# Queries spread by two products per group, part of the key work moved to GpSimd, and the bias product and the last norm rearranged

### What is the reference?

```python
a = ln(x)
q, k, v = (a @ W.T + b for W, b in ((Wq, bq), (Wk, bk), (Wv, bv)))    # each split into 16 heads of 8
q = q * cos + rotate_half(q) * sin
k = k * cos + rotate_half(k) * sin
attn = softmax(q @ k.T / sqrt(8) + causal)
x = x + ln((attn @ v) @ Wo.T + bo)
t = lambda y, w, s: (y @ w.T) * s                                     # ternary weights
h = silu(t(ln(x), w1, s1)) * t(ln(x), w2, s2)                         # 512 wide
h = gelu(t(gelu(t(h, h1, s1h)), h2, s2h))
x = x + ln(t(h, w3, s3))
```

### Which lines change?

- qspread: one selection matrix for each part and group instead of one for each part, group and head. Two products of 128 columns give a group in place of eight. The separation by heads moves to ScalarE: qset makes four copies for each group, each scaled per partition by a 0/1 column (heads). The selection matrices are filled by 3 copies instead of 12.
- kproj is split into two tasks of one product, each with its own bank, and kturn likewise.
- The key sums of chunks 1 to 3 and the low parts of chunks 2 and 3 move from VectorE to GpSimd. VectorE centres one tile of each chunk instead of two, ScalarE three.
- The tiles are normalised in place (XN goes). The transfers of key groups 1 and 2 go by halves, in alternation.
- The bias product of the output projection is a task of its own (bias) that needs no attention result. The copy of the second projection to SBUF goes.
- w3 is scaled in the planned order. The last product, norm and store are done for one half of the rows and then the other.
- The planner's estimates, slacks and priorities change, and BATCH (weighted sums in a row) is 6 instead of 7. The order of the units stays.

```diff
-SPREADS = [(1, 0, T // 2), (1, T // 2, T // 2), (2, 0, T), (3, 0, T)]
-VECTOR_TILES = 2
-VECTOR_LOWS = (0, 1, 2, 3)
-BATCH = 7
+SPREADS = [(1, 0, T // 2), (2, 0, T // 2), (1, T // 2, T // 2), (2, T // 2, T // 2), (3, 0, T)]
+VECTOR_TILES = 1
+VECTOR_LOWS = (0, 1)
+VECTOR_SUMS = (0,)
+BATCH = 6
...
-        add("dve", 0.6, 0.09, ("ksum", k), ("kturn", k))
+        add(*(("dve", 0.6, 0.09) if k in VECTOR_SUMS else ("pool", 1.2, 0.08)), ("ksum", k), ("kturn", k, 0), ("kturn", k, 1))
...
             stage = 0
         elif kind in ("max", "reduce"):
-            stage = 1.0 + 0.01 * key[1] if key[1] > 1 else 0.4
+            stage = 1.0 + 0.01 * key[1] if key[1] > 2 else 0.4
...
         elif kind in ("vproj", "vset") or kind in ("qspread", "qset") and key[1:] != (0, 0):
-            stage = 0.95
+            stage = 1.5
...
-            def kproj(k):
+            def kproj(k, a):
                 pe.wait_ge(xt_copied, nth("xt", k))
-                claim("kproj", k)
-                for a in range(2):
-                    last = nc.tensor.matmul(PS[:, bank("kproj", k) + a, :], const("wk")[:, a * C:(a + 1) * C], XT[:, chunk(k)],
-                                            start=True, stop=True)
-                last.then_inc(k_proj, 1)
+                claim("kproj", k, a)
+                nc.tensor.matmul(PS[:, bank("kproj", k, a), :], const("wk")[:, a * C:(a + 1) * C], XT[:, chunk(k)],
+                                 start=True, stop=True).then_inc(k_proj, 1)
...
             def qspread(j, n):
-                pe.wait_ge(selects_set, 4)
+                pe.wait_ge(selects_set, nth("selects", 1))
                 pe.wait_ge(q_split, nth("qturn", j))
                 claim("qspread", j, n)
                 for i in range(2):
-                    out = PS[:, bank("qspread", j, n) + i, :].rearrange("p (b h q) -> p h b q", h=HG, q=STEP)
-                    for head in range(HG):
-                        for part, q in enumerate((Qhigh, Qlow)):
-                            last = nc.tensor.matmul(out[:, head, :, :], qsel[:, part, 2 * n + i, head, :],
-                                                    q[:, j * P:(j + 1) * P].rearrange("p (b q) -> p b q", q=STEP),
-                                                    start=(part == 0), stop=(part == 1))
+                    for part, q in enumerate((Qhigh, Qlow)):
+                        last = nc.tensor.matmul(PS[:, bank("qspread", j, n), i * P:(i + 1) * P], qsel[:, part, 2 * n + i, :],
+                                                q[:, j * P:(j + 1) * P], start=(part == 0), stop=(part == 1))
                 last.then_inc(q_spread, 1)
...
                 for i in range(2):
-                    last = nc.scalar.activation(QB[:, 2 * n + i, mine, :, :].rearrange("p b h i -> p (b h i)"),
-                                                PS[:, bank("qspread", j, n) + i, :], ACT.Copy)
+                    tile = PS[:, bank("qspread", j, n), i * P:(i + 1) * P].rearrange("p (b q) -> p b q", q=STEP)
+                    for head in range(HG):
+                        last = nc.scalar.activation(QB[:, 2 * n + i, mine, head, :], tile, ACT.Copy,
+                                                    scale=const("heads")[:, head:head + 1])
                 last.then_inc(q_set, 1)
...
-            def proj(j):
-                claim("proj", j)
-                tile = PS[:, bank("proj", j), 0:C]
+            def bias(j):
+                claim("bias", j)
                 pe.wait_ge(tail_loaded, 48)
                 pe.wait_ge(ones_set, 1)
-                nc.tensor.matmul(tile, ones[:, :], bo[:, :], start=True, stop=False)
+                nc.tensor.matmul(PS[:, bank("bias", j), 0:C], ones[:, :], bo[:, :], start=True, stop=False)
+
+            def proj(j):
                 pe.wait_ge(a_biased, nth("abias", j))
-                nc.tensor.matmul(tile, aT[:, j, :], wo[:, :], start=False, stop=True).then_inc(projected_ready, 1)
+                nc.tensor.matmul(PS[:, bank("bias", j), 0:C], aT[:, j, :], wo[:, :], start=False,
+                                 stop=True).then_inc(projected_ready, 1)
...
-            for k in range(FT):
-                pe.wait_ge(g2_done, k + 1)
-                for j in range(OWN):
+            for j in range(OWN):
+                for k in range(FT):
+                    pe.wait_ge(g2_done, k + 1)
                     last = nc.tensor.matmul(PS[:, 4 + j, 0:C], hC[:, k, j * P:(j + 1) * P], w3[:, k, :],
                                             start=(k == 0), stop=(k == FT - 1))
-            last.then_inc(y2_ready, 1)
+                last.then_inc(y2_ready, 1)
...
+            def ksum(k):
+                pool.wait_ge(k_turned, max(nth("kturn", k, a) for a in range(2)))
+                nc.gpsimd.tensor_tensor(K1[:, chunk(k)], K1[:, chunk(k)], K2[:, chunk(k)], ALU.add).then_inc(k_summed[k], 1)
...
             def ln0(j):
                 dve.wait_ge(projected_ready, nth("proj", j))
-                if j:
-                    nc.vector.tensor_copy(yb[:, :], PS[:, bank("proj", j), 0:C]).then_inc(y_copied, 1)
-                    dve.wait_ge(y_copied, 1)
...
-            dve.wait_ge(y2_ready, 1)
-            y2 = [PS[:, 4 + j, 0:C] for j in range(OWN)]
-            norm_stats(y2, [4, 5], 2 * OWN + 1)
-            normed([yn[:, j, :] for j in range(OWN)], y2, [4, 5], 2 * OWN + 1).then_inc(y_normed, 1)
-            dve.wait_ge(y_normed, 1)
-            dve.wait_ge(x1_ready, OWN)
-            nc.vector.tensor_tensor(yn[:, :, :], x1[:, :, :], yn[:, :, :], ALU.add).then_inc(out_ready, 1)
+            def middle(j):
+                dve.wait_ge(y2_ready, j + 1)
+                norm_stats([PS[:, 4 + j, 0:C]], [4 + j], 2 * OWN + 1 + j)
+                nc.vector.tensor_scalar(yn[:, j, :], PS[:, 4 + j, 0:C], mv2[:, 4 + j, 0:1], None, ALU.subtract).then_inc(y_centred, 1)
+
+            def last_sum(j):
+                dve.wait_ge(y_rstd, 2 * OWN + 1 + j)
+                dve.wait_ge(y_centred, j + 1)
+                dve.wait_ge(x1_ready, OWN)
+                nc.vector.scalar_tensor_tensor(out=yn[:, j, :], in0=yn[:, j, :], scalar=rstd2[:, 4 + j:5 + j], in1=x1[:, j, :],
+                                               op0=ALU.mult, op1=ALU.add).then_inc(out_ready, 1)
+
+            middle(0)
+            last_sum(0)
+            middle(1)
+            last_sum(1)
```

More of the change, by code:

```diff
@@ L41 @@
 _at = 0
-for _name, _n in (("ident", P), ("wk", 2 * C), ("bk", 2), ("spare", 1), ("wq", 2 * C), ("wv", C), ("bq", 2),
+for _name, _n in (("ident", P), ("wk", 2 * C), ("bk", 2), ("spare", 1), ("heads", HG), ("wq", 2 * C), ("wv", C), ("bq", 2),
                   ("cosq", ROWS), ("sinq", ROWS), ("bv", 1), ("vmask", 1), ("scales", 4 * FT)):
@@ L120, in plan @@
         add("act", 0.48, 0.13, ("xt", k), ("turn", k))
-        add("pe", 1.75, 0.15, ("kproj", k), ("xt", k), banks=2)
-        add("dve", 1.33, 0.09, ("kturn", k), ("kproj", k), ("tables", k))
-        add("dve", 0.6, 0.09, ("ksum", k), ("kturn", k))
+        for a in range(2):
+            add("pe", 0.88, 0.15, ("kproj", k, a), ("xt", k), banks=1)
+            add("dve", 0.66, 0.09, ("kturn", k, a), ("kproj", k, a), ("tables", k))
+        add(*(("dve", 0.6, 0.09) if k in VECTOR_SUMS else ("pool", 1.2, 0.08)), ("ksum", k), ("kturn", k, 0), ("kturn", k, 1))
         add("act", 0.5, 0.13, ("khigh", k), ("ksum", k))
@@ L129, in plan @@
         add("act", 0.5 if k else 0.75, 0.13, ("vset", k), ("vproj", k))
-    for n in range(4):
+    for n in range(2):
         add("act", 0.75, 0.13, ("selects", n), ("keys", 0), ("zero", n > 0))
@@ L135, in plan @@
         for n in range(2):
-            add("pe", 1.8, 0.2, ("qspread", j, n), ("qturn", j), *[("selects", i) for i in (1, 2, 3)], banks=2)
-            add("act", 0.98, 0.13, ("qset", j, n), ("qspread", j, n))
+            add("pe", 0.45, 0.2, ("qspread", j, n), ("qturn", j), ("selects", 1), banks=1)
+            add("act", 1.5, 0.13, ("qset", j, n), ("qspread", j, n))
     for n, (g, at, size) in enumerate(SPREADS):
@@ L167, in plan @@
         add("dve", 0.2, 0.09, ("abias", j), ("aturn", j))
-        add("pe", 0.5, 0.2, ("proj", j), ("abias", j), banks=1)
-        add("dve", 1.0, 0.09, ("ln0", j), ("proj", j))
+        add("pe", 0.3, 0.2, ("bias", j), ("w3", 0), banks=1)
+        add("pe", 0.3, 0.2, ("proj", j), ("abias", j), ("bias", j))
+        add("dve", 0.75, 0.09, ("ln0", j), ("proj", j))
         add("pool", 0.6, 0.08, ("lroot", j, 0), ("ln0", j))
@@ L186, in plan @@
         elif kind in ("max", "reduce"):
-            stage = 1.0 + 0.01 * key[1] if key[1] > 1 else 0.4
+            stage = 1.0 + 0.01 * key[1] if key[1] > 2 else 0.4
         elif kind in ("st", "exp", "pv"):
             stage = {"st": 2.0, "exp": 2, "pv": 3}[kind]
-        elif kind in ("whigh", "wlow"):
+        elif kind in ("whigh", "wlow", "wscale"):
             stage = 9
+        elif kind == "bias":
+            stage = 5
         elif kind == "selects":
@@ L194, in plan @@
```

(53 more changed lines are left out.)

48 lines of the change are left out of this document (26 added, 22 removed).

### What did one profiled run look like?

One profiled execution on the slowest core, in us unless ns is written; L12 is line 12 of the kernel. 1 busy time (PEld: TensorE's weight loads), 2 busy tenths in 40 slices (PEclk: granted clock), 3 DMA queues, 4 the chain that ended last, 5 costly groups with the idle time before them and its releaser, 6 DMA issues.

```text
span 135.2 us, 3651 instructions; the slowest of 8 cores (131.5 to 135.2 us)
## 1 busy us (share of the span) xinstructions
PE 120.3 (89%) x1318; PEld 88.7 (66%) x1319; DVE 85.8 (63%) x254; ACT 79.0 (58%) x188; POOL 46.6 (34%) x103
## 2 busy tenths in 40 slices
PE   5966999999999998999799999999997697999930
PEld 2424576986886775766476777857775435999930
DVE  5747299979969699988969769501026654805032
ACT  7809267592189736764648767599696101847400
POOL 8703200200002421018996999421475151000020
PEclk9996899999999999999999999999999769999998
DMA  3999940500005799988400000000000000000001
GB/s 93 174 212 311 260 101 0 116 5 0 0 0 119 160 194 238 262 206 249 105 5 2 0 5 0 5 2 5 0 5 5 0 0 0 0 5 0 0 0 39
DMA packets 5314, 9.74 MB, mean 72 GB/s; under 512 B 561, under 2 KB 2098, under 8 KB 5106
## 3 DMA queue, kind: packets, MB, share of 16 engines
q1 hardware_dynamic: 5298, 9.52, 28.9%
HBM read 7.02 MB, written 0.13 MB: 53 GB/s over the span
## 4 chain that ended last, share of the span: by engine, by line
PE 64%; issue 18%; DMA 5%; DVE 5%; POOL 3%; ACT 2%; SPq 1%; POOLq 1%; ACTq 0%
PE PS L623 15%; PE PS L604 14%; PE PS L638 14%; PE PS L542 5%; DMA X<-in_x 5%; PE PS L584 4%; PE PS L561 3%; PE PS L535 2%; PE PS L552 2%; POOL rstd L878 2%; PE PS L572 1%; PE PS L612 1%; POOL w L887 1%; PE PS L660 1%; PE PS L645 1%
## 5 line engine op out<-in xcount | busy, mean ns | idle before, releaser
L786 ACT ACTIVATE PR<-PS 128x512 f32<-128x512 f32 (+3 forms) x96 | 38.3, 501 | 11.6 <-PE PS L623 11.0
L966 DVE TENSOR_REDUCE mpart<-PS 128x1 f32<-128x1024 f32 (+3 forms) x40 | 35.6, 900 | 5.6 <-PE PS L604 5.4
L851 POOL TENSOR_SCALAR_AFFINE_SELECT PR<-PR 128x64 f32<-128x64 f32 x64 | 15.3, 257 | 42.5 <-ACT PR L786 41.6
L623 PE MATMUL PS<-QB,KP 128*128 128x512 f32 (+3 forms) x96 | 25.8, 360 | 0.4 <-ACT PR L786 0.3
L604 PE MATMUL PS<-KP,QB 128*128 128x512 f32 (+1 forms) x80 | 24.9, 399 | 0.3
L638 PE MATMUL PS<-PR,V 128*9 128x128 f32 (+7 forms) x768 | 20.9, 242 | 1.1 <-issue 0.9
L623 PEld LDWEIGHTS PS<-QB,KP 128*128 128x128 f32 x96 | 16.2, 189 | 5.5 <-ACT PR L786 2.8
L638 PEld LDWEIGHTS PS<-PR,V 128*9 128x9 f32 x768 | 15.0, 90 | 7.1 <-issue 5.5
L604 PEld LDWEIGHTS PS<-KP,QB 128*128 128x128 f32 x80 | 13.0, 188 | 4.9 <-issue 3.0
L527 PE MATMUL PS<-warm 128*128 128x512 bf16 x42 | 12.6, 466 | 1.6 <-POOL warm L830 1.4
L973 DVE CUSTOM_DVE_ANT_0 junk<-PS,mask 128x256 bf16<-128x256 f32 x32 | 13.2, 416 | 0.0
(11 more groups left out here) (120 smaller groups left out, 199.1 us busy)
## 6 DMA issues: line engine op xcount, KB each, us to landing
h<-in_h SPq DMA_DIRECT2D x2, 1024.0 KB, 10.5
X<-in_x SPq DMA_DIRECT2D x4, 256.0 KB, 7.4
cos<-in_cos SPq DMA_DIRECT2D x4, 256.0 KB, 8.4
sin<-in_sin SPq DMA_DIRECT2D x4, 256.0 KB, 8.3
KP<-Khigh SPq DMA_DIRECT2D x4, 256.0 KB, 4.4
KP<-Khigh SPq DMA_DIRECT2D x4, 128.0 KB, 2.4
KP<-Klow SPq DMA_DIRECT2D x2, 256.0 KB, 5.2
w<-in_w SPq DMA_DIRECT2D x1, 512.0 KB, 5.8
```

What stands on the lines that cost most here:

```text
L623: nc.tensor.matmul(PS[:, bank("st", s), 0:HG * n], KP[:, g, kt * P:(kt + 1) * P], queries, start=True, stop=True).then_inc(st_ready, 1)
L786: nc.scalar.activation(PR[:, s % PRING, :, P - n:P].rearrange("p h (b i) -> p b h i", i=STEP), PS[:, bank("st", s), 0:HG * n].rearrange("p ...
L851: nc.gpsimd.affine_select(tile, tile, [[0, HG], [CORES, STEP]], ALU.is_ge, 0.0, base=CORES - 1, channel_multiplier=-1).then_inc(masked, 1)
L966: last = nc.vector.tensor_reduce(mpart[:, u, at, k // PIECE:k // PIECE + 1], tile[:, 0:plain], AX.X, ALU.max)
```

### How fast was the old version?

| | before |
|---|---|
| time, median of 3 runs | 137.82 us (137.25 to 146.97) |
| profiled execution, its own time | 136.91 us |
| span of its slowest core | 135.2 us (cores: 131.5 to 135.2) |
| TensorE busy | 120.3 us, 89% |
| TensorE weight loads | 88.7 us, 66% |
| VectorE busy | 85.8 us, 63% |
| ScalarE busy | 79.0 us, 58% |
| GpSimd busy | 46.6 us, 34% |

### What was expected?

The prediction took TensorE, with VectorE close behind, to bound the kernel from 20 to 40 us. Its terms, -3.3 - 0.5 - 0.3 - 0.2 + 0.4 = -3.9 us, gave 133.9 us, range 131.6 to 137.0 us.

### Did it help?

Change in run time: +2.1%.

The changed kernel took 141.62 us (median of 4 runs, 139.88 to 143.62) beside 137.53 us for the kernel before; the ratio is 1.0214, with the interval 1.0113 to 1.0315. It is slower; whether by more than 2% is not settled by this interval. Ratios compare fast runs alone, leaving out those in which one half of the chip ran longer at a lower granted clock or which took over 1.5% more than the fastest, and so differ from the ratios of the medians. The profiled execution took 139.88 us, with a span of 138.2 us on its slowest core, number 6.

What follows compares the result with a forecast made beforehand.

Steps and rivals of the forecast that it cites:

- Of the 5.2 us I expect 3.3 us to reach the end: Query spread, 16 products for 64: 5.2 us leave TensorE, of which 3.3 us shorten the kernel, later stages being partly bound elsewhere.
- the way to a slower kernel: ScalarE's longer query copies and slower GpSimd key sums delay first maxima and key transfers: 138.5 us; slower had chance 0.05.
- They were put at 300 ns: ScalarE's 32 query copies of 128 columns: estimated 300 ns each, +4.8 us, with room on ScalarE for most.
- At the start 0.4 us was put down as lost: First chunk's chain: one tile less on VectorE to centre, one more on ScalarE, lengthening it by about 0.4 us.
- Early bias and dropped copy: Before the feed-forward part: early bias takes 0.50 us and the dropped copy 0.30 us off the chain.
- Last norm by halves: At the kernel's end: gains about 0.2 us, as the second half queues on VectorE behind the first.
- The rival: Slower key sums on GpSimd, with ScalarE's longer query copies, hold up maxima and key transfers: 138.5 us; slower had chance 0.05.

### Why was the prediction wrong?

**The step that failed: "Of the 5.2 us I expect 3.3 us to reach the end".** The forecast took 5.2 us of products off TensorE by spreading the queries with 16 products instead of 64, and held that ScalarE, mostly idle from 30 to 35 us, had room for 32 small copies in place of 8 large ones. TensorE did lose the work, and none of it reached the end. The main cause of the slower kernel is the four scaled copies, of 128 columns each, by which ScalarE now separates the heads of each query group. Eight of them take 2.07 us for two groups, where two copies of 0.60 us did it before, and they stand in ScalarE's fixed order right ahead of what TensorE needs next. In the changed kernel TensorE waits 2.4 us for them in front of the products for row maxima, where in the kernel before it was idle for 0.3 us in all in front of those products (slowest core of each). Its idle time from 20 to 100 us rose from 1.4 to 6.5 us on the median core, as much as was saved. With one copy of 512 columns a group and all else of the change kept, the kernel took 0.9894 of the time before (0.9741 to 1.0046) where the change took 1.0214 (1.0113 to 1.0315), and the median core was 3.0 us faster. With the shorter spread and its four copies alone put into the kernel before, in the old order, the median core lost 4.1 us up to the end of the first attention unit.

The copies are not all of the miss. With one copy a group TensorE's idle time is still 4.2 us, and the median core is 2.3 us ahead of the kernel before at the end of the third unit but only 0.7 us at the end of the kernel, where the forecast had 3.9 us in all. The rest went in the later units and ahead of the feed-forward part, as told below. The forecast did name the longer copies as the way to a slower kernel, at 138.5 us, but together with the key sums and with a chance of 0.05.

**The size of the copies was right, their place was not.** They were put at 300 ns and are busy for 275 ns each. What misled was an average over one stretch, from 30 to 35 us, in which ScalarE was busy for 0.82 of 5 us. In the stretch just before, on the same core of the kernel before, it was busy for 4.79 us (the fourth busy time of the line):

```profile
25.00:30.00 5.00, 4.96 (x38) 4.54 (x38) 4.03 (x13) 4.79 (x10) 0.77 (x1) 1.00 0.27 60
```

Between 25 and 30 us ScalarE is busy for 5.00 of 5 us in the changed kernel, and TensorE for 2.70. At the start 0.4 us was put down as lost; the first product for maxima came 0.9 us later, although with the shorter spread alone it came 1.5 us earlier.

**A price that the forecast had none of: the granted clock.** In the kernel before it stays at 1.00, which is 2.4 GHz, from 20 to 100 us on all eight cores. With the shorter spread and its copies alone it was 0.68, 0.64, 0.54 and 0.77 in four of the six stretches of 5 us from 20 to 50 us on core 6, after stretches in which TensorE was busy for only 3.00 to 4.06 us, so it spent part of each at 1.2 GHz. The first unit took 21.8 us on the three cores whose clock fell once and briefly, and up to 25.2 us on others, with 5.8 to 6.5 us of idle time from 20 to 100 us on all of them; so most of this difference is the clock, and not the waiting itself. In the changed kernel three of eight cores meet it there, with 20.3 to 20.8 us for that unit against 19.4 us.

**Early bias and dropped copy: 0.8 us expected, 1.7 us lost.** Issuing the bias product of the output projection early and leaving out a copy were to shorten the chain ahead of the feed-forward part. The terms were read from a chain that the new order no longer follows. Before, the output projection and norm of the second half of the rows ran beside the last weighted sums, and its transpose came 2.3 us after the last unit's end; now it comes after 4.6 us. The 14 filler products (products without use that keep TensorE busy), which stand behind that transpose by number and not by time, then outlast what they were to bridge: the last tile was ready at 113.15 us and was taken at 116.09 us. With 5 fillers this stage was 2.9 us shorter and the feed-forward part 1.9 us longer, at a granted clock of 0.50 from 110 to 115 us and 0.57 from 115 to 120 us on core 3. So 14 fillers in place of 5 cost 1.0 us net.

**Last norm by halves: 0.2 us expected, 0.8 us gained.** From the last product to the end it takes 4.5 us instead of 5.3 us. The second half does queue on VectorE, as was said, but the first half's statistics are taken while the last products run (from 132.83 us on core 6, with products to 133.68 us).

**Key sums on GpSimd: feared, and not a cost.** The rival held that the slower sums (1.31 us each, 0.69 us on VectorE) would hold up the keys. With the three sums back on VectorE the median core was 2.7 us slower, at a ratio of 1.039 (1.026 to 1.0519). In this order of work, moving them was the good part of the change: VectorE's queue was the nearer limit. The low parts of two chunks, which moved too, were not tested.

**What the slowest core adds.** In the changed kernel TensorE pauses for 1.5 to 2.1 us near 60 us on four of eight cores, and the time counts the slowest. With three quarters of two weight matrices not loaded, the pause was at most 0.15 us on all eight, and the slowest core's lag behind the median, counted from the first norm statistics, fell from 2.9 to 1.2 us. A gain in the time itself isn't shown: it was 140.01 us, at a ratio of 1.0127 (0.9864 to 1.0391), and the first unit met a fallen clock on all eight cores. In the kernel before one core shows such a pause, of 0.90 us at 66.7 us.

**What stays open.** Units 4 to 8 together take 1.4 us more than before, in every variant of the changed kernel (36.8 to 37.1 us against 35.6 us). The shorter spread isn't the reason, as with it alone they took 35.5 us. The new order puts other maxima and other runs of weighted sums there; no run took this apart. It is open too why the first product for maxima comes after 21.6 us even with one copy a group, no earlier than the 21.7 us before, where the shorter spread in the old order had it after 20.2 us.

### What carries over to other kernels?

When work moves from a busy engine to an idle one, look at the moment of each handover and not at the average: list what the receiving engine's queue holds at the instant at which the giving one will ask for the result, and add the longer work there. Here TensorE lost more than its idle time, as its granted clock fell behind the waits, so a gain that turns into waits can end as a loss. Fillers are sized by the gap that they bridge; when the order around them changes, they are to be sized again, and both the wait and the clock behind it read from the trace.

### What did the runs show of the hardware?

- TensorE may stand still for want of its own instructions; the profile doesn't say so, it is inferred. TensorE's pause near 60 us went with the start of the transfer of one packet of instructions (16 KB) over 21 cores of four kernels (4.7 us after the end of the second attention unit: 0.41 us; 8.1 us after it: 3.70 us), and it vanished when 1.5 MB of weight loads were left out. The Trainium skill (Runtime: NRT & Kernel Launch, "Instruction fetch mechanics") says that each sequencer fetches its next block of instructions by a DMA queue of its own while it works on the present one, and that the cost is mostly hidden. That agrees with the eleven other cores of these kernels, whose packet started by 4.5 us and whose pause was at most 0.15 us. On the 21 cores, with weight loads under way (265 GB/s from 55 to 60 us on core 6 of the changed kernel), it wasn't hidden if the inference holds, and the measurement decides.
- In the kernel before, one norm of 128 columns on VectorE took 1.27 us beside GpSimd's scaling of w3, which ran from 110.74 to 112.00 us; GpSimd's instruction had started 0.07 us earlier. The same norm of the other half of the rows, with GpSimd idle, took 0.35 us, and so it was on all eight cores (1.27 or 1.28 us, and 0.34 or 0.35 us). In the changed kernel, which scales w3 earlier, both took 0.35 us. To the time this was worth little, as the fillers ran until 111.99 us and the slow norm ended at 112.08 us. The Trainium skill (SBUF — State Buffer, "Who interferes with whom") says that VectorE's two-port modes and GpSimd share a pair of ports, and that the later one waits for the whole instruction. On this the trace agrees.

The two lines of the kernel before that show it, from the timeline of core 0:

```profile
105.58 0.35 DVE L1018 TENSOR_SCALAR yn<-own,mv,rstd 128x128 f32<-128x128 f32 x1 [0.37 <-POOL rstd L878]
...
110.81 1.27 DVE L1018 TENSOR_SCALAR yn<-own,mv,rstd 128x128 f32<-128x128 f32 x1 [0.67 <-POOL rstd L878]
```
